# Two attention blocks on one core: inverse sums, V's weights, the copy of k and the last P V tiles moved

## The diff under test

Five things are changed together.

- The inverse sums lie in memory by partition (128 x 4 in place of 4 x 128), so each partition writes 16 bytes in one piece; the multiplications read the spread copy through a strided view.
- The write of layer 0's last inverse sums, the load of V's weights and the read of the sums are issued in that order, where the write and the read stood before the load. The copy of k is issued behind two stores of layer 1's second half, before it was behind three.
- The `lo` part of the normed next image is subtracted on GpSimd, behind groups 12 and 13, where VectorE did it.
- P V tiles 2 and 3 of the second half of layer 1 go to the two transpose banks. The row of score offsets (`trow`) goes to these banks as well.
- Each of those two P V tiles is computed in two halves of its sum. K and q of the next image stand between the halves of tile 2, and the first two score tiles of the next batch, with their row maxima and exponentials, between the halves of tile 3 (before, they opened the next batch).

```diff
-        R_D = dram("inverse_sums", [2, GRP, P])
+        R_D = dram("inverse_sums", [2, P, GRP])
...
+        rbv = [rb[:, n, :].rearrange("c (p g) -> c g p", g=GRP) for n in range(2)]
+        def by_block(a):
+            return a.rearrange("c (g p) -> c g p", g=GRP)
...
-            def spread_inverse(c, slot):
+            def inverse_out(c, slot):
                 sp.wait_ge(rb_free, c + 1)
                 sp.wait_ge(inv_done, c + 1)
-                sp.dma_start(R_D[slot].rearrange("g p -> p g"), rinv[:, slot, :],
-                             allow_slow_non_contiguous=True).then_inc(r_mid, 16)
+                sp.dma_start(R_D[slot], rinv[:, slot, :]).then_inc(r_mid, 16)
+            def inverse_in(c, slot):
                 sp.wait_ge(r_mid, 16 * (c + 1))
-                src = R_D[slot].rearrange("g p -> (g p)").rearrange("(a n) -> a n", a=1)
+                src = R_D[slot].rearrange("p g -> (p g)").rearrange("(a n) -> a n", a=1)
                 sp.dma_start(rb[:, slot, :], src.broadcast_to([P, HALF])).then_inc(r_in, 16)
...
-                    for g in range(1, 4):
+                    for g in range(1, 4 if p < PAIRS - 1 else 3):
                         spread_inverse(b * R_BATCH + 4 * p + g, g % 2)
...
+                inverse_out(b * R_BATCH + GROUPS0 - 1, 1)
                 k, n = pv_bank(b, GROUPS0 - 2)
                 sp.wait_ge(o_ready[k], n + 1)
                 sp.dma_start(wv_place[:].bitcast(F32), WV_D).then_inc(wv_in, 16)
+                inverse_in(b * R_BATCH + GROUPS0 - 1, 1)
...
-                for c in ORDER1[1][:-1]:
-                    store(b, 1, c)
+                store(b, 1, 0)
+                store(b, 1, 1)
                 next_first(s_unit(b, S_K0), s_unit(b, S_Q0))
-                store(b, 1, ORDER1[1][-1])
+                store(b, 1, 2)
+                store(b, 1, 3)
...
             with pe.Fori(0, B) as b:
-                s_take(att(b, 1))
-                scores0(b, 0)
-                scores0(b, 1)
...
-                unit = s_unit(b, S_TROW)
-                dst = s_take(unit)
                 for h in range(NH):
-                    last = split_mm(dst[:, h * HALF:(h + 1) * HALF], cut(tw, 0, P), cut(xn, h * HALF, (h + 1) * HALF))
-                last.then_inc(s_ready[unit[0]], 1)
+                    pe.wait_ge(t_free[h], b * T_BATCH + (T_ROW + 1))
+                    split_mm(tps[h][:], cut(tw, 0, P), cut(xn, h * HALF, (h + 1) * HALF)).then_inc(t_ready[h], 1)
...
-                pv1(1, 2)
+                first, second = range(MT // 2), range(MT // 2, MT)
+                pv1(1, 2, ms=first)
                 pe.wait_ge(wqk_in, b * (16 * PAIRS) + 96)
-                channel_unit(s_unit(b, S_K0), wqk, P, applied(b, GN_AGAIN))
+                channel_unit(s_unit(b, S_K0), wqk, P, rests(b, GN_AGAIN))
                 channel_unit(s_unit(b, S_Q0), wqk, 0)
-                pv1(1, 3)
+                pv1(1, 2, ms=second)
+                pv1(1, 3, ms=first)
+                scores0(b, 0, 1)
+                scores0(b, 1, 1)
+                pv1(1, 3, ms=second)
...
-                if 0 <= k - 2 < KT:
-                    next_lo(b, k - 2)
...
                 residual(1, 0)
-                residual(1, 2)
-                k_lo(s_unit(b, S_K0), b * E_BATCH + (E_PRO + E_K0), 0)
                 residual(1, 1)
+                k_lo(s_unit(b, S_K0), b * E_BATCH + (E_PRO + E_K0), 0)
                 q_lo(s_unit(b, S_Q0), b * E_BATCH + (E_PRO + E_Q0), 0)
+                residual(1, 2)
+                for u in range(2):
+                    row_max(s_unit(b, S_BATCH + u), None, u)
                 residual(1, 3)
...
+            def next_rest(b, k):
+                pool.wait_ge(gn_hi, applied(b, GN_NEXT) + k + 1)
+                op.tensor_tensor(nlo[k], xa[:, k, :], nhi[k].bitcast(F32), ALU.subtract).then_inc(next_lo, 1)
+                pool.wait_ge(next_lo, b * KT + k + 1)
...
-                op.tensor_tensor(hi[w, cols], osum[w, :], rb[w, g % 2, :], ALU.mult).then_inc(o_hi, 1)
+                op.tensor_tensor(by_block(hi[w, cols]), by_block(osum[w, :]), rbv[g % 2][w], ALU.mult).then_inc(o_hi, 1)
...
+                    if g in (GROUPS0 - 4, GROUPS0 - 3):
+                        pool.wait_ge(o_split, b * GROUPS0 + g + 2)
+                        for k in range(2):
+                            next_rest(b, 2 * (g - (GROUPS0 - 4)) + k)
```

More of the change, by code:

```diff
@@ L46 @@
 S_K1 = S_LAST1 + 2 + MT // 2 - 1
-S_TROW = S_K1 + KT
-S_V1 = S_TROW + 1
+S_V1 = S_K1 + KT
 S_S1 = S_V1 + MT // 2
-S_P1 = S_S1 + MT
-S_K0 = S_P1 + 1
+S_K0 = S_S1 + MT
 S_Q0 = S_K0 + 1
 S_BATCH = S_Q0 + 1
-T_S1 = UNITS
-T_BATCH = T_S1 + MT
+T_ROW = UNITS
+T_S1 = T_ROW + 1
+T_P1 = T_S1 + MT
+T_BATCH = T_P1 + 1
 M_BATCH = UNITS + MT
@@ L72 @@
 U_COEF = U_VAR + 2
-ORDER1 = ((0, 1, 2, 3), (0, 2, 1, 3))
 assert S_BATCH % 2 == 0 and PRO % 2 == 0
@@ L102 @@
 BANK_POST = (GROUPS0, FILLS)
-BANK_BATCH = (GROUPS0 + 5, FILLS + 4)
+BANK_BATCH = (GROUPS0 + 4, FILLS + 4)
 def last_k(p):
@@ L230, in attention_blocks @@
         gn_next = sem("gn_next")
+        next_lo = sem("next_lo")
         gn_hi = sem("gn_hi")
@@ L285, in pv1_bank, with rests @@
         def pv1_bank(b, h, c):
-            return post(b, 2 + h * KT + (c if c < 2 or h == 0 else 2))
+            return post(b, 2 + h * KT + c)
         def applied(b, which):
             return 0 if which == GN_FIRST else b * A_BATCH + A_PRO + (which - 1) * KT
+        def rests(b, which):
+            return 0 if which == GN_FIRST else b * (2 * KT) + (which - 1) * KT
         GN_AGAIN = 3
@@ L366, in _, with spread_inverse @@
             sp.wait_ge(qk_out, QK_OUT)
-            def spread_inverse(c, slot):
+            def inverse_out(c, slot):
                 sp.wait_ge(rb_free, c + 1)
                 sp.wait_ge(inv_done, c + 1)
-                sp.dma_start(R_D[slot].rearrange("g p -> p g"), rinv[:, slot, :],
-                             allow_slow_non_contiguous=True).then_inc(r_mid, 16)
+                sp.dma_start(R_D[slot], rinv[:, slot, :]).then_inc(r_mid, 16)
+            def inverse_in(c, slot):
                 sp.wait_ge(r_mid, 16 * (c + 1))
-                src = R_D[slot].rearrange("g p -> (g p)").rearrange("(a n) -> a n", a=1)
+                src = R_D[slot].rearrange("p g -> (p g)").rearrange("(a n) -> a n", a=1)
                 sp.dma_start(rb[:, slot, :], src.broadcast_to([P, HALF])).then_inc(r_in, 16)
+            def spread_inverse(c, slot):
+                inverse_out(c, slot)
+                inverse_in(c, slot)
             def double_k(p):
@@ L393, in store @@
                 cols = slice(h * HALF, (h + 1) * HALF)
-                if (h, c) == (1, 2):
-                    unit = s_unit(b, S_P1)
-                    sp.wait_ge(s_free[unit[0]], unit[1] + 2)
+                if h == 1 and c >= 2:
+                    sp.wait_ge(t_free[c - 2], b * T_BATCH + (T_P1 + 2))
                 else:
@@ L445, in _ @@
                 spread_inverse(b * R_BATCH + GROUPS0, 0)
-                for c in ORDER1[0]:
+                for c in range(KT):
                     store(b, 0, c)
-                unit = s_unit(b, S_P1 - 1)
+                unit = s_unit(b, S_S1 + MT - 1)
                 sp.wait_ge(s_ready[unit[0]], unit[1] + 1)
@@ L545, in channel_unit, with scores0 @@
                                                  for k in range(KT)])
-            def scores0(b, u):
+            def scores0(b, u, ahead=0):
                 p, i = divmod(u, BLK)
@@ L551, in scores0 @@
                 if i == 0:
-                    pe.wait_ge(k_dup, b * (64 * PAIRS) + p * 64 + 64)
+                    pe.wait_ge(k_dup, b * (64 * PAIRS) + (ahead * PAIRS + p) * 64 + 64)
                     if p > 0:
@@ L555, in scores0 @@
                         pe.wait_ge(o_free[k], n + 1)
-                unit = att(b, u)
+                unit = s_unit(b, ahead * S_BATCH + u)
+                if u == 0:
+                    s_take(s_unit(b, ahead * S_BATCH + 1))
                 dst = s_take(unit)
@@ L653, in _ @@
             v_units([pro_unit(2 + n) for n in range(MT // 2)], wbig[0])
+            scores0(0, 0)
+            scores0(0, 1)
             with pe.Fori(0, B) as b:
-                s_take(att(b, 1))
-                scores0(b, 0)
-                scores0(b, 1)
                 for u in range(UNITS):
@@ L673, in _ @@
                 pe.wait_ge(wv_in, b * 16 + 32)
-                pe.wait_ge(gn_lo, applied(b, GN_NEXT) + KT)
+                pe.wait_ge(next_lo, b * KT + KT)
                 xs, wv = (nhi, nlo), split_place(wv_place[:])
@@ L686, in _ @@
                 pe.wait_ge(m_in, b * 32 + 32)
-                arrival = applied(b, GN_OWN)
+                arrival = rests(b, GN_OWN)
                 channel_units([s_unit(b, S_K1), s_unit(b, S_K1 + 1)], wbig[0], (0, P),
@@ L708, in scores1, with pv1 @@
                     last.then_inc(s_ready[unit[0]], 1)
-                def pv1(h, c, blocks=range(GRP)):
+                def pv1(h, c, blocks=range(GRP), ms=range(MT)):
```

(56 more changed lines are left out.)

5 lines of the change are left out of this document (1 added, 4 removed).

## The program it belongs to

```python
def block(x, heads):                     # layer 0: heads=8, layer 1: heads=1
    n = group_norm(x, 32 groups) * gamma + beta
    q, k, v = Wq @ n + bq, Wk @ n + bk, Wv @ n + bv
    for each head:
        attn = softmax(q.T @ k * d ** -0.5, axis=-1)
        o = v @ attn.T
    return x + Wp @ o + bp
out = block(block(x, 8), 1)
```

## Baseline

| What | Value |
| --- | --- |
| Time, median of 3 runs | 3676.07 us (3672.39 to 3677.16) |
| The profiled execution's own time | 3673.43 us |
| Its span | 3671.6 us |
| TensorE (PE) busy | 3478.3 us, 95% |
| TensorE weight loads (PEld) | 2589.5 us, 71% |
| VectorE (DVE) busy | 2033.5 us, 55% |
| ScalarE (ACT) busy | 1521.1 us, 41% |
| GpSimd (POOL) busy | 492.7 us, 13% |
| Mean busy share of the DMA engines | 26.9% (hardware queue) |
| Granted TensorE clock, mean | 0.977 |

### Its profile

The page is one execution under the profiler, slowest core; times in us unless marked ns, Lnnn a source line. Parts: engine busy times, 40 slices in busy tenths (PEclk is TensorE's granted clock), DMA queues, the critical chain, the costliest instruction groups (busy, mean ns, idle before and its releaser), DMA issues.

```text
span 3671.6 us, 48495 instructions
## 1 busy us (share of the span) xinstructions
PE 3478.3 (95%) x17372; PEld 2589.5 (71%) x17372; DVE 2033.5 (55%) x2916; ACT 1521.1 (41%) x2365; POOL 492.7 (13%) x384
## 2 busy tenths in 40 slices
PE   9998999989999899998999989999899989999899
PEld 6665876658766587666876668766786657866587
DVE  4576346762467535674356833667345673467634
ACT  1554226542265323662146612455125552255422
POOL 0122002220022100231002300022001230012200
PEclk8999999999999999999999999999999999999999
DMA  8223023230333303322032220332213321133302
GB/s 322 47 70 99 17 84 76 58 101 12 98 64 64 103 9 101 55 64 101 15 110 50 58 98 30 98 58 50 95 41 90 78 51 71 47 97 71 92 24 75
DMA packets 150337, 270.19 MB, mean 74 GB/s; under 512 B 83904, under 2 KB 94400, under 8 KB 139200
## 3 DMA queue, kind: packets, MB, share of 16 engines
q1 hardware_dynamic: 150080, 266.83, 26.9%
HBM read 200.43 MB, written 29.66 MB: 63 GB/s over the span
## 4 chain that ended last, share of the span: by engine, by line
PE 76%; issue 8%; DVE 7%; DMA 7%; ACT 2%; DVEq 0%; SPq 0%; ACTq 0%
PE ops L490 17%; PE sps L527 13%; PE sps L490 10%; PE sps L561 9%; PE ops L584 9%; PE tps L571 9%; PE sps L504 5%; DMA inverse_sums<-rinv 4%; DVE nmax L1046 3%; DMA wv_place<-wv_split 2%; PE sps L624 1%; DVE p_odd L1052 1%; PE sps L477 1%; ACT pr L779 1%; PE tps L470 1%
## 5 line engine op out<-in xcount | busy, mean ns | idle before, releaser
L779 ACT ACTIVATE pr<-sps,nmax 128x1024 f32<-128x1024 f32 x576 | 643.1, 1117 | 737.7 <-DVE nmax L1046 433.6
L1046 DVE TENSOR_REDUCE nmax<-sps 128x1 f32<-128x1024 f32 x512 | 623.3, 1219 | 162.6 <-PE sps L561 140.0
L571 PE MATMUL tps<-idn,pr 128*128 128x128 f32 x4608 | 617.5, 275 | 43.3 <-DVE p_odd L1052 32.7
L571 PEld LDWEIGHTS tps<-idn,pr 128*128 128x128 f32 x4608 | 538.1, 141 | 146.5 <-DVE p_odd L1052 44.0
L490 PE MATMUL sps<-kq,xn 128*128 128x512 f32 x1536 | 362.8, 393 | 0.0
L1295 POOL TENSOR_TENSOR kq<-osum,rb 64x512 fp32r<-64x512 f32 x64 | 82.0, 1281 | 2053.9 <-DMA rb<-inverse_sums 1695.8
L561 PE MATMUL sps<-kq 128*128 128x512 f32 x1024 | 298.8, 416 | 39.8 <-DMA kq<-kq 22.7
L490 PEld LDWEIGHTS sps<-kq,xn 128*128 128x128 f32 x1536 | 284.8, 188 | 57.3
L490 PE MATMUL ops<-pt,v 128*128 128x512 f32 (+1 forms) x1728 | 316.2, 343 | 0.0
L490 PE MATMUL ops<-xn,wqk 128*128 128x512 f32 x1152 | 294.3, 402 | 10.3 <-DVE kb L1023 10.3
L490 PEld LDWEIGHTS ops<-pt,v 128*128 128x128 f32 x1728 | 273.2, 189 | 37.4
(11 more groups left out here) (128 smaller groups left out, 4034.3 us busy)
## 6 DMA issues: line engine op xcount, KB each, us to landing
rb<-inverse_sums SPq DMA_DIRECT2D x144, 256.0 KB, 4.8
wqk<-wqk_split SPq DMA_DIRECT2D x33, 1024.0 KB, 7.5
pt<-m_split SPq DMA_DIRECT2D x16, 2048.0 KB, 16.8
kq<-kq SPq DMA_DIRECT2D x68, 256.0 KB, 4.0
y<-in_x SPq DMA_DIRECT2D x8, 2048.0 KB, 7.8
kb<-kb SPq DMA_DIRECT2D x64, 256.0 KB, 4.0
wp<-wp_split SPq DMA_DIRECT2D x32, 512.0 KB, 5.2
xa<-in_x SPq DMA_DIRECT2D x8, 2048.0 KB, 11.0
```

Of the source, the lines that this page charges most:

```text
L571: last = nc.tensor.transpose(tps[h][:, j * P:(j + 1) * P], pr[:, i % 2, (4 * h + j) * P:(4 * h + j + 1) * P], idn[:])
L779: nc.scalar.activation(pr[:, i % 2, :], sps[unit[0]][:], ACT.Exp, bias=nmax[:, i % 4:i % 4 + 1], accum_out=rsum[:, i // GRP % 2, i % GRP:i ...
L1046: op.tensor_reduce(out=nmax[:, i % 4:i % 4 + 1], in_=src[:], axis=AX.X, op=ALU.max, negate=True).then_inc(maxed, 1)
```

## A guess before measuring

The prediction took TensorE, busy for 95% of the span, to bound the kernel, so gains come only where it waits. Terms: 73 + 25 + 32 + 20 + 12 - 2 = 160 us less, about 3516 us, between 3488 and 3570 us.

## Measured

The kernel now needs 3.5% less time.

The changed kernel takes 3546.29 us (median of 4 runs, 3545.42 to 3550.48) where the kernel before took 3676.36 us beside it: a ratio of 0.9651 (95% interval 0.9634 to 0.9667), 130 us less. The forecast was 3516 us, between 3488 and 3570 us.

The account below looks back on a forecast made before the run.

Parts of the forecast that it names:

- the seam between batches: Between batches, TensorE's waits for the copy of k (22.7 us) and first exponentials (15.8 us): 32 of 38.5 us go.
- The end of layer 0: Layer 0's end in each batch: shorter sums' write and earlier V's weights remove 73 us of waits, 25 us of slow matmuls.
- 73.3 us of waits: At layer 0's end, TensorE's waits for normalized output (24.8 us) and V's weights (48.5 us); nearly all to go.
- 25 us of slow matmuls: The 24 matmuls behind layer 0's stall: 8.61 us to about 5.5 us, another 3.1 us in each of 8 batches.
- the forecast's list: TensorE's waits named at layer 0's end: normalized output, 24.8 us, and V's weights, 48.5 us.
- issuing V's weights ahead: At layer 0's end, V's weights issued once their place is free, some nine microseconds earlier; within the 73.3 us.
- 20 us of slow matmuls: Matmuls behind the waits at the seam between batches: an estimated 20 us gained.
- The rest of the next norm on GpSimd: Four subtractions a batch leave VectorE where TensorE waits for P copies, 32.7 us in all; 12 us gained.
- Strided reads: Strided reads of the inverse sums, off the path for most groups; with two extra score tiles at the end, 2 us lost.
- room for four subtractions: GpSimd, 13% busy, has room for four more operations.
- the slower outcome: GpSimd's subtractions and strided multiplications slow VectorE's P copies and delay the last heads' output: about 3700 us, chance 0.03.

## Looking back

### Why the prediction was right, and which term was too large

The forecast was 160 us less, 3516 us; measured were 130 us less, 3546.29 us, within the range. The main cause of the gain is the inverse sums' write in 16-byte pieces. Put alone into the kernel before it gave 3607.08 us, 97 us below the 3704.49 us of the kernel before on the same chip, and 69 us below the 3676.36 us that this took beside the changed kernel; taken out of the changed kernel it cost 63 us. Second is the seam between batches, where 35 us of TensorE's waits went and 12 us of another came. Third is the subtraction on GpSimd, worth 16 us alone and 24 us in the changed kernel. The parts overlap, so what they cost when undone does not add up to 130 us. The P V tiles in the transpose banks and the split of tile 2 were undone in no run of their own; the one wait that came with them is 1.3 us over the run, for VectorE to empty a transpose bank.

*The end of layer 0 was the stall to remove: right. That nearly all of its 73.3 us of waits and 25 us of slow matmuls would go: too large; this is the term that was mis-sized.* Measured, 51.3 us of the waits went and 22.0 us stayed. The 25 us of slow matmuls were worked out from one batch, in which the 24 matmuls behind the stall took 8.61 us. Over the eight batches they took 7.21 to 8.61 us before and 7.18 to 7.37 us after, and V's matmuls became only 4.6 us shorter over the run (238.4 to 233.8 us): behind waits of 2.7 to 2.9 us they ran nearly as slowly as behind waits of 3.1 to 10.5 us. Another 8.9 us went where the forecast had counted none, in the projection matmuls behind the wait for the normalized output (56.1 to 47.2 us). Together that is 65 us in place of 98.

The step that failed is the end of the forecast's list. It took the two releasers in the table of waits, the normalized output and V's weights, as the only things TensorE needed there. The bank for V's first product also has to be emptied by an addition on VectorE, and that stood in VectorE's order behind the wait for the last spread sums. While V's weights came last, it did not show in the table of waits; the timeline of the kernel before has it (start us, us, engine, line, operation):

```profile
1687.09 2.36 DVE L1108 TENSOR_TENSOR y<-sps,y 128x1024 f32<-128x1024 f32 x2
...
1690.07 3.77 PE L504 MATMUL sps<-wv_place,kq 128*128 128x512 f32 x8 [6.18 <-DMA wv_place<-wv_split]
```

The first of these two additions ended some 1.8 us before TensorE went on, and this is so in each of the 8 batches (it starts 2.97 to 3.09 us before), so earlier weights alone could have won no more than that in a batch. With the first two additions moved ahead of the wait for the spread sums the changed kernel took 3511.52 us, 35 us less: the 22.0 us of waits were gone, and V's matmuls took 220.7 us, 13.1 us less. With that the whole 73.3 us of waits and some 27 us of slow matmuls are gone from this place, as many as the forecast had counted, though it had counted the matmuls from the longest batch.

*That issuing V's weights ahead was part of the gain: wrong in its reason.* With the weights put back behind the read of the sums the kernel took 3538.26 us, not slower. The weights had been late because the write in front of them took 8 to 12 us, and a short write cured both.

*The seam would give 32 us of waits and 20 us of slow matmuls: right in size.* The 20 us had been worked out from no row. TensorE's waits for the copy of k and the first exponentials fell from 38.5 to 1.7 us. The score, transpose and projection matmuls that stand at the seam became some 17 us shorter over the whole run (298.8 to 287.3, 617.5 to 614.1 and 294.3 to 292.1 us for their groups); how much of that lies at the seam was not taken apart, and the subtraction on GpSimd alone brought the transposes to 614.3 us. What the forecast missed is a new wait of some 12 us: VectorE goes from its last residual around the loop in 2.88 us, which before lay under TensorE's longer wait, and the first copy of P now waits for it. With both first copies of P made by ScalarE instead the time stayed as it was (3542.90 us), since the third maximum is late with it. The two parts of the seam also need each other: with the copy of k late and the score tiles early the kernel took 3627.97 us, slower than with both undone (3603.50 us, on another chip). Both of these are dearer than the seam of the kernel before, since the copy comes later in them than it did there.

*The rest of the next norm on GpSimd would give 12 us: the sign right, the size somewhat low.* TensorE's total wait for copies of P did not move (32.7 and 33.0 us), which looks as if nothing had been gained; two changes hide in that row, some 12 us less at the end of layer 0 and some 12 us more at the seam. Put alone into the kernel before this part gave 16 us. Undoing it in the changed kernel cost 24 us, of which 13.5 us are that wait and the rest mostly slower matmuls behind it, in a stretch with a mean granted clock of 0.88. Those slow matmuls are not what the change removed: one group of P V matmuls took 253.0 us there, but 247.7 us in the kernel before and 246.2 us in the changed one.

*Strided reads would cost little, off the path for most groups, and GpSimd has room for four subtractions: nearly right.* GpSimd's multiplications went from 1281 to 1536 ns and VectorE's from 692 to 1065 ns, and in the changed kernel TensorE had no wait for GpSimd, so the slower outcome, with the last heads' output held back by it, did not come. But one strided multiplication of each batch stands on the path, the one between the last spread sums and VectorE's addition: it took 1.09 us in place of 0.69 us, some 3 us of the 22.0 us that stayed over 8 batches.

By the two traces the end of layer 0 gave 65 us and the seam 35 + 17 - 12 = 40 us (1.7 us of a new issue wait taken off); with the 16 us of GpSimd's part alone that is 121 of the 130 us measured, where the forecast had 98, 52 and 12 us. The rest was not taken apart.

### What to carry to other kernels

When a stall is to go, list everything the stalled instruction needs, its output bank included, and ask in what order the engine that frees the bank works: the next releaser may be a few microseconds behind the first, and only its order may have to change. Price the slow matmuls behind a stall from all batches and not from one, and do not count on them while a part of the stall stays: here cutting the waits from 48.5 to 22.0 us in sum gave back 4.6 us of V's matmuls, and removing the rest 13.1 us. A row of waits that keeps its total can hold a gain and a new loss; look at where in the batch its entries lie. And before issuing a transfer earlier, see whether the one that held it back can be made short, by a layout in which each partition writes one piece.

### What the runs showed of the hardware

- The same 2 KB written as 4-byte pieces landed 8 to 12 us after issue in the chain of the kernel before (10.6 us at the median on the chip where that kernel took 3704.49 us), and as one 16-byte piece per partition after 1.9 us at the median. The time from the write's issue to that of the read behind it had medians of 9.0 and 9.2 us in two kernels with 4-byte pieces and of 10.6 us in a third on that chip; with 16-byte pieces it was 2.0 to 2.2 us on three chips. That this is why the kernel before took some 30 us longer on one chip is not shown.
- Reading one of two operands at a stride of 16 bytes costs both engines, in the changed kernel's groups (busy us, mean ns):

```profile
L1320 POOL TENSOR_TENSOR kq<-osum,rb 64x512 fp32r<-64x512 f32 x64 | 98.3, 1536 | 1985.6 <-DVE osum L1093 1983.8 <-POOL gs L1304 1.9
```

```profile
L1266 DVE TENSOR_TENSOR osum<-ops,rb 128x512 f32<-128x512 f32 x48 | 51.1, 1065 | 118.9 <-PE ops L508 117.9
```

  That is 20% more on GpSimd (1281 ns before) and 54% more on VectorE (692 ns). The Trainium skill, GPSIMD Engine Reference, section "Performance pitfalls for Q7 kernels", gives for kernels on GpSimd about 50% more per element for reads at a step over 8 bytes. The trace agrees in direction, but shows 20% for this operation, where only one of its inputs is strided.
- VectorE's first instruction of a loop round came 2.88 to 3.36 us after the last of the round before in the seams shown, with nothing waited for that the profile shows (22.0 us over the 7 turns of the changed kernel). The Trainium skill, Runtime: NRT & Kernel Launch, section "Instruction fetch mechanics", says that a taken branch to instructions outside the engine's small window makes it fetch them before it goes on. The gap at the loop's turn fits that; no run here shows the fetch itself.
- TensorE's clock behind a wait: with 2.8 us of wait in the changed kernel the next 7.4 us had a mean grant of 0.77, and with the wait taken away the same 24 matmuls took 5.74 us in place of 7.36 us. In the kernel before, with waits of 3.1 to 10.5 us, they took 7.21 to 8.61 us, and not the longest behind the longest wait.
